# A vision tower of 64 images in a pipeline of steps: the loop of steps written out, and four stages in another order on their engines

## The chip, the cores and the metric

The kernel runs on one core of one Trainium2 chip. The metric is the device time of one execution, in microseconds, median of the runs shown. Engines are TensorE (PE; PEld is its weight load), VectorE (DVE), ScalarE (ACT), GpSimd (POOL) and SyncE (SP), which issues the DMAs here. Each engine works through its own list of instructions in order; semaphores tie the lists together.

## What is computed

Each of 64 images becomes 196 tokens of 192 channels (patches of the image and of four shifted copies, one product), then a causal attention with 12 heads of 16 channels, then a second causal attention with 3 heads ("experts") of 64 channels, weighted by a gate. All is float32.

```python
def reference(x, ...):
    h = _L0_tok_ref(x, L0_tok_W, L0_tok_b)                    # (64, 196, 192)
    h = h + _L0_attn_ref(_layernorm(h, axis=-1), ...)         # 12 heads, causal, relative positions
    h = h + _L0_ffn_ref(_layernorm(h, axis=-1), ...)          # 3 experts, causal, top-2 gate
    return h

# attention: q, k, v = split(x @ w_attn + b_attn)
scores = einsum('bhid,bhjd->bhij', q * scale, k) + einsum('bhid,jd->bhij', q * scale, rel)
y = einsum('bhij,bhjd->bhid', softmax(where(causal, scores, -inf)), v) @ w_proj + b_proj
# experts: e == 0 has a convolution of 3 taps over its queries; then per expert
att = softmax(where(causal, einsum('btd,bsd->bts', qe, ke) * scale, -inf))
out = concat(att @ ve, weighted by the two largest gates) @ Wp + bp
```

## The kernel before

The first 200 us or so make the tokens of all images and write them to `h_tokens` in DRAM. Then a software pipeline runs over the images, one image in and one out per step. Its stages are NEXT (load, layer norm statistics), A (queries, keys, values), B (scores for the row maxima), C (scores again with the maximum subtracted, exponentials, product with the values), DE (projection, residual, second norm, feed-forward queries and keys, their maxima) and F (feed-forward scores, exponentials, output). In one step stage A works on image n, B on n-1, C on n-2, DE on n-3 and F on n-4. The 196 tokens are two blocks of 98 rows, the partitions.

Each engine has a hand-written list of what it does in a step. `steps(eng)` drives the lists: the first eight steps (PRE = 2 turns of QUAD = 4) are written out, then `eng.Fori(PRE, TURNS - 1)` runs a turn of four steps 13 times on that engine, which makes 12 jumps back, and the last eight steps are written out. In the loop the counts that semaphores are compared with are kept in registers. The PSUM tensors X, Y, Z and W are shared by several stages; `BANK_USERS` is the order in which they take turns, and `wait_bank` waits for the user before.

Names that the prediction uses:
- TensorE: `y1` transposes the attention output (`W<-w,yT`, L931), `a1` and `d1` transpose `xn` and `xn2` (L778), `b_group(g)` computes masked scores of three heads into X (`X<-maskn,ident`, `X<-kstack,qstack`), `c_group(g)` into Y (`Y<-qstack,kstack`), `qk_whole` and `qk_sides` are the two halves of the product for queries and keys (`Z<-xnT,tables`; the sides use 64 rows), `cp_whole` and `cp_side` those of the projection (`W<-tables,ynT`), `f1` the feed-forward scores (`Y<-fq,fk` to `Y<-fmT,sel`), `f2` their product with the values (`W<-vf,fprobs`), `e2` transposes `fmparts`, `f3` transposes `comb` (`W<-w,comb`).
- VectorE: `max_b(g)` takes row maxima of a B group (`mxb<-X`), `max_pairs` joins two of them (`mx<-mxb`), `qk_sums` and `qk_rests` make `qksum` and `qkrest` for the three-part bf16 split of queries and keys, `residual_first` and `norm_second_stats` make `h2` and `vare2`, `gate_last` ends the gate, `combine` makes `comb`.
- ScalarE: `highs` and `mids` write parts 0 and 1 of the split, `exp_f` and `exp_c(g)` are exponentials (`fprobs`, `probs`), `apply_second` makes `xn2` (shown as `xn<-h,shift,rstd`), `turned_in` copies transposed tiles out of PSUM, `apply_first` makes the next `xn`.
- GpSimd: `deviation_second` makes `rstd` and `shift` from `vare`, `causal` and `causal_c(g)` clear the masked entries, `lows` writes part 2 of the split (`parts<-qkrest,parts`, L688), `split_b` splits the maxima (`negative`, `mpad`).
- SP: `stacks` copies the parts into `qstack` and `kstack` by twelve DMAs per image, part by part as they are ready; `maxima` copies the row of maxima behind them.

## Time and profile before

| | |
|---|---|
| median of 3 runs | 2063.84 us (2044.25 to 2077.14) |
| profiled execution | 2056.5 us, span 2054.8 us |
| mean granted TensorE clock | 0.901 of 2.4 GHz |
| PE busy | 1813.6 us, 88% |
| PEld busy | 1583.5 us, 77% |
| DVE busy | 1253.7 us, 61% |
| ACT busy | 894.7 us, 43% |
| POOL busy | 887.8 us, 43% |

The span is the time from the first to the last instruction of the profiled execution. Busy times of engines overlap, so their shares don't add up. Matmuls are pipelined and their ends are modelled, so a busy TensorE isn't one at its peak. In rows in order of time, a time in square brackets is how long the engine was idle ahead of the row, and what released it.

### The profile page before, as it was taken

The page shows a single profiled execution, that of the slowest core. Times are in us where ns is not written, and L with a number is a line of the kernel's source. Part 1 is how long each engine was busy: PE and PEld are TensorE (multiplying, and loading weights), DVE is VectorE, ACT ScalarE, POOL GpSimd, SP SyncE. Part 2 cuts the span into 40 slices and gives each one's busy share as a digit, 9 for nine tenths or more (in the row PEclk, how much of TensorE's full clock was granted, in tenths as well). Part 3 has the DMA queues.
Part 4 walks back from the last instruction along what each step waited for, and adds up shares of the span by engine and source line. Part 5 has one row for each costly group of instructions (what it writes and reads, how often), then busy time and mean ns, then how long its engine had stood idle before and what let it go on. Part 6 is the DMA issues. An engine that isn't in the chain of part 4 may idle for free.

```text
span 2054.8 us, 50082 instructions
## 1 busy us (share of the span) xinstructions
PE 1813.6 (88%) x16884; PEld 1583.5 (77%) x16884; DVE 1253.7 (61%) x3943; ACT 894.7 (44%) x2113; POOL 887.8 (43%) x2318
## 2 busy tenths in 40 slices
PE   7999479999898989989898989898989899899987
PEld 7999367878787877878777878787878788777875
DVE  7311346667566656767576757676775567677653
ACT  0000145555354545545454545454544445455542
POOL 2000145555345444545354545454544444455451
PEclk9999679988888888999899989998998879999996
DMA  7777122112121111112121212121211211122110
GB/s 293 248 250 264 50 56 55 49 52 55 38 55 46 49 44 47 54 50 60 38 61 50 55 52 59 47 58 50 55 50 46 55 46 49 44 59 57 50 28 10
DMA packets 149125, 145.32 MB, mean 71 GB/s; under 512 B 19857, under 2 KB 143761, under 8 KB 144529
## 3 DMA queue, kind: packets, MB, share of 16 engines
q1 hardware_dynamic: 134736, 132.40, 21.9%
q10 hardware_dynamic: 14144, 9.64, 1.5%
q8 instruction: 156, 2.56, 0.5%
q14 instruction: 89, 0.72, 0.1%
HBM read 64.00 MB, written 19.27 MB: 41 GB/s over the span
## 4 chain that ended last, share of the span: by engine, by line
issue 31%; PE 24%; POOL 22%; ACT 5%; DVE 5%; POOLq 1%; SPq 1%; DMA 0%; DVEq 0%; ACTq 0%
PE Z L782 8%; POOL probs L673 6%; PE W L782 5%; PE X L782 4%; POOL rstd L654 3%; PE W L855 3%; ACT xn L1114 2%; POOL hr L695 2%; POOL shift L657 2%; POOL h L702 2%; PE W L778 2%; ACT parts L1111 2%; PE Y L782 2%; ACT probs L1128 2%; PE W L931 1%
## 5 line engine op out<-in xcount | busy, mean ns | idle before, releaser
L1128 ACT ACTIVATE probs<-Y 98x490 f32<-98x490 f32 (+1 forms) x512 | 245.8, 532 | 283.1 <-PE Y L782 280.0
L1296 DVE TENSOR_REDUCE mxb<-X 98x5 f32<-98x490 f32 (+1 forms) x512 | 291.9, 612 | 105.2 <-PE X L782 95.6
L654 POOL TENSOR_TENSOR rstd<-vare,mhalf 98x2 f32<-98x2 f32 x128 | 89.8, 701 | 377.9 <-DVE vare L1279 372.0
L673 POOL TENSOR_SCALAR_AFFINE_SELECT probs<-probs 98x294 f32<-98x294 f32 x512 | 217.3, 448 | 0.0
L782 PE MATMUL Y<-qstack,kstack 99*98 99x196 bf16 (+1 forms) x1536 | 162.8, 248 | 48.9 <-ACT fprobs L1120 48.9
L1330 DVE TENSOR_SCALAR conv_t<-fq,convs 64x196 f32<-64x196 f32 x64 | 38.7, 605 | 264.0 <-ACT fq L1114 264.0
L738 POOL TENSOR_TENSOR fnegative<-nought,fmx 98x6 f32<-98x6 f32 x64 | 13.3, 207 | 431.3 <-DVE fmx L1358 431.3
L782 PEld LDWEIGHTS Y<-qstack,kstack 99*98 99x98 bf16 x1536 | 133.1, 140 | 61.6 <-ACT fprobs L1120 59.0
L782 PE MATMUL Z<-xn2T,tables 128*128 128x196 f32 (+1 forms) x768 | 176.3, 412 | 0.2 <-ACT xn2T L1111 0.2
L670 POOL TENSOR_TENSOR hold<-mhalf 98x1 f32<-98x1 f32 x320 | 90.6, 283 | 191.4 <-ACT probs L1128 185.6
L782 PE MATMUL Z<-xnT,tables 128*96 128x196 f32 (+1 forms) x1024 | 171.1, 358 | 0.7 <-ACT xnT L1111 0.7
L782 PE MATMUL X<-maskn,ident 98*98 98x294 bf16 (+2 forms) x704 | 145.4, 297 | 28.9 <-DVE fmx L1358 12.5
L855 PE MATMUL W<-vf,fprobs 98*98 98x65 f32 x1152 | 151.5, 304 | 7.2 <-POOL fprobs L673 2.2
L855 PEld LDWEIGHTS W<-vf,fprobs 98*98 98x98 f32 x1152 | 144.6, 219 | 13.5 <-issue 13.5
L688 POOL TENSOR_TENSOR parts<-qkrest,parts 96x784 bf16<-96x784 f32 x64 | 106.9, 1670 | 102.6 <-ACT parts L1111 102.6
L782 PE MATMUL X<-kstack,qstack 96*98 96x196 bf16 (+1 forms) x1536 | 148.2, 234 | 0.0
L329 PE MATMUL Y<-weff,xts 128*128 128x192 f32 x768 | 132.2, 330 | 15.1 <-DVE weff L404 15.1
L782 PEld LDWEIGHTS Z<-xnT,tables 128*96 128x96 f32 (+1 forms) x1024 | 124.2, 170 | 26.4 <-issue 17.1
L782 PEld LDWEIGHTS Z<-xn2T,tables 128*128 128x128 f32 (+1 forms) x768 | 134.2, 229 | 8.3 <-issue 1.0
L329 PEld LDWEIGHTS Y<-weff,xts 128*128 128x128 f32 x768 | 127.7, 193 | 15.1 <-DVE weff L404 15.1
L782 PEld LDWEIGHTS X<-kstack,qstack 96*98 96x98 bf16 x1536 | 137.5, 130 | 2.3
L782 PE MATMUL W<-tables,xn2T 128*98 128x224 f32 (+1 forms) x512 | 134.1, 389 | 0.0
(157 smaller groups left out, 4078.1 us busy)
## 6 DMA issues: line engine op xcount, KB each, us to landing
qstack<-parts SPq DMA_DIRECT2D x384, 73.5 KB, 2.7
kstack<-parts SPq DMA_DIRECT2D x384, 73.5 KB, 2.7
xts<-xt SPq DMA_DIRECT2D x24, 1152.0 KB, 5.5
ha<-h_tokens SPq DMA_DIRECT2D x64, 147.0 KB
hr<-h_tokens SPq DMA_DIRECT2D x64, 147.0 KB
out<-res SPq DMA_DIRECT2D x64, 147.0 KB
h_tokens<-hos ACTq DMA_DIRECT2D x96, 96.0 KB, 3.7
xts<-xe SPq DMA_DIRECT2D x8, 1152.0 KB, 5.4
```

The source lines that it names most:

```text
L329: mm = nc.tensor.matmul(to, x[:, c, n], weff[:, variant(rc, cc, c), :], start=(c == 0), stop=(c == CHUNKS - 1))
L654: o.mark(nc.gpsimd.tensor_tensor(r[:, :], var[:, :], mhalf[:, :], ALU.pow))
L657: nc.gpsimd.tensor_tensor(to[:, :], to[:, :], r[:, :], ALU.mult).then_inc(sem[done], 1)
L670: nc.gpsimd.tensor_tensor(hold[:, n:n + 1], mhalf[:, 0:1], mhalf[:, 1:2], ALU.subtract)
L673: nc.gpsimd.affine_select(out=own_blocks, in_=own_blocks, compare_op=ALU.is_ge, fill=0.0, base=0, pattern=[[0, E], [1, TB]], channel_multi ...
L688: nc.gpsimd.tensor_tensor(parts[:, k, 2, :], qkrest[:, :], parts[:, k, 1, :], ALU.subtract).then_inc(sem["qk_lo"], 1)
L695: nc.gpsimd.tensor_tensor(flat(hr[:, k]), flat(hr[:, k]), flat(projbias[:, :, :]), ALU.add).then_inc(sem["hr_ready"], 1)
L702: nc.gpsimd.tensor_tensor(flat(h2[:, k]), flat(h2[:, k]), w128[0:TB, C128["wpb"]], ALU.add).then_inc(sem["h2b_ready"], 1)
L782: return nc.tensor.matmul(to, stationary, moving, start=start, stop=stop, skip_group_check=True)
L855: mm = nc.tensor.matmul(to, fprobs[:, bank, col:col + TB], vf[:, k, kb, e, :], start=(kb == 0), stop=(kb == b))
L1128: nc.scalar.activation(probs[:, g, bank, 0:USED[bank]], Y[0:TB, bank, 0:USED[bank]], ACT.Exp).then_inc(sem["cexp"], 1)
L1296: nc.vector.tensor_reduce(mxb[:, g, 5 * bank:5 * bank + blocks], X[0:TB, bank, 0:blocks * TB].rearrange("p (n j) -> p n j", n=blocks), AX_ ...
```

## The change

The steps are no longer driven by a loop: `steps()` yields all 68 steps as written-out code on every engine, and the tests for register values go. Four lists of a step are put in another order:
- TensorE: `c_group(0)` goes ahead of `b_group(0)`; `qk_sides` goes from ahead of the second halves of projection and values to behind `f1`; `d1` goes from behind `b_group(3)` to ahead of it.
- ScalarE: `highs` goes from ahead of `values_a` to behind `apply_second`; `xn2T` is copied ahead of `mids`.
- VectorE: `qk_sums` goes from ahead of `residual_first` to behind `max_b(2)`; `gate_last` goes ahead of `qk_rests`.
- GpSimd: `lows` goes from ahead of `causal_c(2)` to behind `split_b`.

```diff
-def steps(eng):
-
-    for i in range(PRE):
-        for u in range(QUAD):
-            yield Step(i, u)
-    with eng.Fori(PRE, TURNS - 1) as i:
-        for u in range(QUAD):
-            yield Step(i, u)
-    for u in range(QUAD + LAST):
-        yield Step(TURNS - 1 + u // QUAD, u % QUAD)
+def steps():
+
+    for n in range(IMAGES + LAST):
+        yield Step(n // QUAD, n % QUAD)
...
@@ pool
                         causal(st, F, fprobs, "fexp", "fmasked")
-                    if full[A]:
-                        lows(st)
                     if full[C]:
                         causal_c(st, 2)
                     if full[B]:
                         split_b(st)
+                    if full[A]:
+                        lows(st)
...
@@ pe
                     if full[A]:
                         a1(st)
+                    if full[C]:
+                        c_group(st, 0)
                     if full[B]:
                         b_group(st, 0)
-                    if full[C]:
-                        c_group(st, 0)
...
                     if full[DE]:
                         cp_whole(st)
-                    if full[A]:
-                        qk_sides()
                     for b in range(2):
...
                     if full[F]:
                         f1(st)
+                    if full[A]:
+                        qk_sides()
                     if full[B]:
                         b_group(st, 2)
                     if full[C]:
                         c_group(st, 2)
+                    if full[DE]:
+                        d1(st)
                     if full[B]:
                         b_group(st, 3)
-                    if full[DE]:
-                        d1(st)
...
@@ act
                     if full[A]:
-                        highs(st)
                         values_a(st)
                     if full[F]:
                         exp_f(st)
                     if full[DE]:
                         apply_second(st)
+                    if full[A]:
+                        highs(st)
                     if full[C]:
                         exp_c(st, 2)
+                    if full[DE]:
+                        turned_in(st, DE, W[:, 0], "xn2T_ps", "xn2T_ready", xn2T)
                     if full[A]:
                         mids(st)
-                    if full[DE]:
-                        turned_in(st, DE, W[:, 0], "xn2T_ps", "xn2T_ready", xn2T)
...
@@ dve
                     if full[F]:
                         gate_top(st)
-                    if full[A]:
-                        qk_sums(st)
                     if full[DE]:
                         residual_first(st)
                         norm_second_stats(st)
                     if full[B]:
                         max_b(st, 2)
                     if full[A]:
-                        qk_rests(st)
+                        qk_sums(st)
                     if full[F]:
                         gate_last(st)
+                    if full[A]:
+                        qk_rests(st)
```

TensorE, from the end of the third C group (`Y<-qstack,kstack`) over the fourth B group (masks and X) to `f2`. Before:

```order
413 L782 MATMUL Y<-qstack,kstack 98x98
414 L782 MATMUL X<-maskn,ident 98x3x98
415 L782 MATMUL X<-maskn,ident 98x294
416 L782 MATMUL X<-kstack,qstack 98x196
417 L782 MATMUL X<-kstack,qstack 98x98
418 L782 MATMUL X<-kstack,qstack 98x196
419 L782 MATMUL X<-kstack,qstack 98x98
420 L782 MATMUL X<-kstack,qstack 98x196
421 L782 MATMUL X<-kstack,qstack 98x98
422 L778 MATMUL W<-w,xn 128x98 x4
423 L855 MATMUL W<-vf,fprobs 98x65 x9
```

and now:

```order
408 L775 MATMUL Y<-qstack,kstack 98x98
409 L771 MATMUL W<-w,xn 128x98 x4
410 L775 MATMUL X<-maskn,ident 98x3x98
411 L775 MATMUL X<-maskn,ident 98x294
412 L775 MATMUL X<-kstack,qstack 98x196
413 L775 MATMUL X<-kstack,qstack 98x98
414 L775 MATMUL X<-kstack,qstack 98x196
415 L775 MATMUL X<-kstack,qstack 98x98
416 L775 MATMUL X<-kstack,qstack 98x196
417 L775 MATMUL X<-kstack,qstack 98x98
418 L848 MATMUL W<-vf,fprobs 98x65 x9
```

The transposes of `xn2` (`W<-w,xn`) stood behind the group and now stand ahead of it.

VectorE, from the sums behind `gate_top` to the fourth group of maxima (`mxb` is a group of maxima, `h<-W,hr` the residual). Before:

```order
253 L1310 TENSOR_TENSOR qksum<-Z,tables 96x784
254 L1457 TENSOR_TENSOR h<-W,hr 98x384
255 L1271 BN_STATS stat<-h 98x6 x2
256 L1275 MEMSET vare 98x2
257 L1277 BN_AGGR mv<-stat 98x2 x2
258 L1279 TENSOR_SCALAR vare<-mv 98x2
259 L1296 TENSOR_REDUCE mxb<-X 98x5
260 L1296 TENSOR_REDUCE mxb<-X 98x4
261 L1320 TENSOR_TENSOR qkrest<-qksum,parts 96x784
262 L1408 TENSOR_SCALAR gate<-gs 98x2
```

and now, from the aggregation of the statistics (`mv`, behind the residual) to `qkrest`:

```order
255 L1269 MEMSET vare 98x2
256 L1271 BN_AGGR mv<-stat 98x2 x2
257 L1273 TENSOR_SCALAR vare<-mv 98x2
258 L1290 TENSOR_REDUCE mxb<-X 98x5
259 L1290 TENSOR_REDUCE mxb<-X 98x4
260 L1304 TENSOR_TENSOR qksum<-Z,tables 96x784
261 L1402 TENSOR_SCALAR gate<-gs 98x2
262 L1406 TENSOR_TENSOR gate<-gate 98x6
263 L1408 TENSOR_REDUCE gs<-gate 98x2
264 L1410 RECIPROCAL gs<-gs 98x2
265 L1412 TENSOR_TENSOR wexp<-gate,gs 98x6
266 L1314 TENSOR_TENSOR qkrest<-qksum,parts 96x784
```

`qksum` stood ahead of the residual and now stands behind the third group of maxima; `qkrest` stood directly behind that group and now comes behind `qksum` and the end of the gate.

GpSimd, from behind the mask of `fprobs` to the split of the maxima. Before:

```order
145 L688 TENSOR_TENSOR parts<-qkrest,parts 96x784
146 L670 TENSOR_TENSOR hold<-mhalf 98x1
147 L673 AFFINE_SELECT probs<-probs 98x3x98
148 L673 AFFINE_SELECT probs<-probs 98x294
149 L725 TENSOR_TENSOR negative<-nought,mxb 98x4
150 L727 TENSOR_TENSOR negative<-nought,mxb 98x4x2
151 L729 TENSOR_TENSOR negative<-nought,mx 98x12
152 L710 TENSOR_TENSOR mpad<-negative,nought 98x2x12
153 L712 TENSOR_TENSOR mrest<-negative,mpad 98x24
154 L714 TENSOR_TENSOR mpad<-mrest,nought 98x2x12
155 L716 TENSOR_TENSOR mpad<-mrest,mpad 98x2x12
```

and now:

```order
145 L663 TENSOR_TENSOR hold<-mhalf 98x1
146 L666 AFFINE_SELECT probs<-probs 98x3x98
147 L666 AFFINE_SELECT probs<-probs 98x294
148 L718 TENSOR_TENSOR negative<-nought,mxb 98x4
149 L720 TENSOR_TENSOR negative<-nought,mxb 98x4x2
150 L722 TENSOR_TENSOR negative<-nought,mx 98x12
151 L703 TENSOR_TENSOR mpad<-negative,nought 98x2x12
152 L705 TENSOR_TENSOR mrest<-negative,mpad 98x24
153 L707 TENSOR_TENSOR mpad<-mrest,nought 98x2x12
154 L709 TENSOR_TENSOR mpad<-mrest,mpad 98x2x12
155 L681 TENSOR_TENSOR parts<-qkrest,parts 96x784
```

`parts<-qkrest,parts` (`lows`) stood first and now stands behind the last `mpad`.

## Rows read from the trace of the kernel before

**Rows 1.** the page's row of the granted TensorE clock, 40 slices of the span, in tenths.

```profile
PEclk9999679988888888999899989998998879999996
```

**Rows 2.** VectorE in order of time: start us, us, line, operation, count.

```profile
328.26 0.56 DVE L1468 TENSOR_TENSOR res<-W,h 98x384 f32<-98x384 f32 x1
...
1963.94 0.56 DVE L1468 TENSOR_TENSOR res<-W,h 98x384 f32<-98x384 f32 x1
```

**Rows 3.** stretches: us, busy us of the engines, PEclk, DMA share, GB/s.

```profile
954.70:978.80 24.10, 22.70 (x247) 19.38 (x247) 19.21 (x59) 13.87 (x33) 13.70 (x36) 1.00 0.22 59
978.80:1015.00 36.20, 28.77 (x243) 25.08 (x242) 17.47 (x60) 13.95 (x34) 13.72 (x36) 0.76 0.15 40
998.40:1002.40 4.00, 1.49 (x17) 1.16 (x15) 3.79 (x14) 2.46 (x7) 2.77 (x6) 0.99 0.29 75
1009.20:1091.00 81.80, 75.67 (x830) 63.99 (x828) 60.21 (x184) 45.56 (x110) 42.18 (x110) 1.00 0.20 54
572.30:579.10 6.80, 6.80 (x33) 6.53 (x34) 3.09 (x6) 2.92 (x6) 5.64 (x15) 0.50 0.35 92
```

**Rows 4.** waits of the whole span: us in total, times, longest.

```profile
PEld W L931 <- issue: 65.8, 26, 3.1
```

**Rows 5.** TensorE in order of time, two steps of the loop.

```profile
931.38 0.86 PE L931 MATMUL W<-w,yT 128*98 128x128 f32 x6
...
942.61 0.59 PE L782 MATMUL Y<-qstack,kstack 99*98 99x196 bf16 x6 [0.63 <-ACT fprobs L1120]
...
944.46 0.53 PE L778 MATMUL W<-w,xn 98*128 98x98 f32 x4 [0.34 <-ACT xn L1114]
...
949.09 0.50 PE L778 MATMUL W<-w,comb 98*128 98x98 f32 x4
...
999.76 0.59 PE L782 MATMUL Y<-qstack,kstack 99*98 99x196 bf16 x6 [1.31 <-ACT fprobs L1120]
...
1002.38 0.89 PE L778 MATMUL W<-w,xn 98*128 98x98 f32 x4 [1.20 <-ACT xn L1114]
```

**Rows 6.** TensorE and its weight loads, a written-out step.

```profile
1860.37 0.84 PE L931 MATMUL W<-w,yT 128*98 128x128 f32 x6
...
1861.74 0.45 PE L782 MATMUL X<-maskn,ident 98*98 98x294 bf16 x2 [0.20 <-DVE fmx L1358]
...
1867.36 0.58 PEld L782 LDWEIGHTS Z<-xnT,tables 64*96 64x96 f32 x8 [0.25 <-issue]
...
1868.59 0.32 PE L782 MATMUL W<-tables,ynT 64*98 64x192 f32 x1
...
1874.22 0.53 PE L778 MATMUL W<-w,xn 98*128 98x98 f32 x4 [1.20 <-ACT xn L1114]
```

**Rows 7.** VectorE, a step of the loop and the written-out one.

```profile
939.41 0.97 DVE L1310 TENSOR_TENSOR qksum<-Z,tables 96x784 f32<-96x784 f32 x1 [0.25 <-PE Z L782]
...
946.26 1.49 DVE L1303 TENSOR_TENSOR mx<-mxb 98x12 f32<-98x12 f32 x1
...
1869.29 0.54 DVE L1457 TENSOR_TENSOR h<-W,hr 98x384 f32<-98x384 f32 x1
...
1870.90 0.17 DVE L1279 TENSOR_SCALAR vare<-mv 98x2 f32<-98x2 f32 x1
...
1872.04 0.96 DVE L1320 TENSOR_TENSOR qkrest<-qksum,parts 96x784 f32<-96x784 f32 x1
```

**Rows 8.** GpSimd, the same two steps.

```profile
943.10 0.20 POOL L657 TENSOR_TENSOR shift<-shift,rstd 98x2 f32<-98x2 f32 x1
...
946.05 1.67 POOL L688 TENSOR_TENSOR parts<-qkrest,parts 96x784 bf16<-96x784 f32 x1 [1.09 <-ACT parts L1111]
...
1872.09 0.97 POOL L657 TENSOR_TENSOR shift<-shift,rstd 98x2 f32<-98x2 f32 x1
```

**Rows 9.** SP's DMA issues in order of time, and from the page: KB, us to landing.

```profile
1876.30 1.24 SPq L613 DMA_DIRECT2D qstack<-parts  x2
...
kstack<-parts SPq DMA_DIRECT2D x384, 73.5 KB, 2.7
```

More of the change, by code:

```diff
@@ L86 @@
 QUAD = 4
-PRE = 2
 TURNS = IMAGES // QUAD
@@ L125, in active @@
     def active(self, stage):
-        return not isinstance(self.i, int) or 0 <= QUAD * self.i + self.u - stage < IMAGES
+        return 0 <= self.image(stage) < IMAGES
     def image(self, stage):
@@ L144, in wait @@
         n = self.image(stage + back)
-        if isinstance(n, int) and (n < 0 or n >= IMAGES):
+        if not 0 <= n < IMAGES:
             return
@@ L155, in wait_bank @@
             n = self.image(stage + back)
-            if not isinstance(n, int) or 0 <= n < IMAGES:
+            if 0 <= n < IMAGES:
                 eng.wait_ge(sem[counter], n * COUNTS[counter] + count)
                 return
-def steps(eng):
-    for i in range(PRE):
-        for u in range(QUAD):
-            yield Step(i, u)
-    with eng.Fori(PRE, TURNS - 1) as i:
-        for u in range(QUAD):
-            yield Step(i, u)
-    for u in range(QUAD + LAST):
-        yield Step(TURNS - 1 + u // QUAD, u % QUAD)
+def steps():
+    for n in range(IMAGES + LAST):
+        yield Step(n // QUAD, n % QUAD)
 class Order:
@@ L627, in _ @@
                 load_h(Step(0, -1))
-                for st in steps(sp):
+                for st in steps():
                     if st.active(NEXT):
@@ L683, in lows @@
                     n = st.image(A + 2)
-                    if not isinstance(n, int) or n >= 0:
+                    if n >= 0:
                         pool.wait_ge(stack_in[st.slot(A + 2, QUAD)], st.turn(A + 2) * 192 + 192)
@@ L743, in _ @@
                 deviation_first(Step(0, -1))
-                for st in steps(pool):
+                for st in steps():
                     full = {stage: st.active(stage) for stage in (NEXT, A, B, C, DE, F)}
@@ L1038, in e2 @@
                     mm.then_inc(sem["fmT_ps"], 1)
-                for st in steps(pe):
+                for st in steps():
                     full = {stage: st.active(stage) for stage in (A, B, C, DE, F)}
@@ L1183, in highs @@
                     n = st.image(A + 2)
-                    if not isinstance(n, int) or n >= 0:
+                    if n >= 0:
                         act.wait_ge(stack_in[st.slot(A + 2, QUAD)], st.turn(A + 2) * 192 + 192)
@@ L1196, in max_rows @@
                     n = st.image(B + 2)
-                    if not isinstance(n, int) or n >= 0:
+                    if n >= 0:
                         act.wait_ge(mrow_in[st.slot(B + 2, QUAD)], st.turn(B + 2) * 16 + 16)
@@ L1217, in _ @@
                 apply_first(Step(0, -1))
-                for st in steps(act):
+                for st in steps():
                     full = {stage: st.active(stage) for stage in (NEXT, A, B, C, DE, F)}
@@ L1462, in residual_last @@
                     n = st.image(F + 2)
-                    if not isinstance(n, int) or n >= 0:
+                    if n >= 0:
                         dve.wait_ge(res_out[k], st.pair(F + 2) * 16 + 16)
@@ L1471, in _ @@
                 norm_first_stats(Step(0, -1))
-                for st in steps(dve):
+                for st in steps():
                     full = {stage: st.active(stage) for stage in (NEXT, A, B, C, DE, F)}
```

## The prediction

> **What bounds the kernel now.** I read the page's clock row first, then the output row of each step for the time of a step, then stretches with the granted clock, then one step in order of time on each engine. TensorE's clock is below 9 tenths in 17 of 40 slices [rows 1]. The last vector operation of a step writes `res`; its starts for steps 4 and 63 are 328.26 and 1963.94 us, so 59 full steps take 1635.7 us, 27.7 us each [rows 2]. 91 us of drain follow. That is long against what a step can be: the stretch 954.70 to 978.80 is one whole step at 1.00 of the clock (2.4 GHz), 24.1 us, with TensorE busy 22.70 and VectorE 19.21 [rows 3]. TensorE sets the pace, and 3.6 us per step go elsewhere, to two places.
>
> One is the loop's back edge. From 978.80 to 1015.00 a step takes 36.2 us at a mean clock of 0.76 [rows 3]. TensorE stands still inside `y1` (L931), with "issue" as the releaser, twice in such a step: its weight loads wait there 65.8 us in 26 waits [rows 4], about 5 us in each of the 12 steps that come after a jump back. The rest of the 12.1 us over a 24.1 us step is half-speed clock and engines that start late.
>
> The other is the clock inside ordinary steps. In a loop step at 2.4 GHz TensorE waits 0.63 us for the feed-forward exponentials ahead of the third score group, and 0.34 us for `xn2` one B group later [rows 5]. After such a pair it falls at 572.3 to 1.2 GHz for 6.8 us, which costs 3.4; after others it doesn't: from 1009.2 to 1091.0 the clock stays at 1.00, over three steps long [rows 3]. After a pair of 1.31 and 1.20 it fell too: the transposes at 1002.38 took 0.89 us for 0.53 [rows 5]. Between the two, behind the wait of 1.31 us alone, it was still granted 0.99 (998.4 to 1002.4) [rows 3].
>
> **Writing the steps out.** The Fori loop of the image pipeline goes on every engine, with its register arithmetic. Its 12 back edges go. Taking 36 us for a step with one (36.2 is the row), those hold 432 us and the other 47 steps share 1204, 25.6 each: this part alone is worth 12 x 10.4 = 125 us. The cost is more code to fetch. The first eight steps and the last eight are written out already; 26 waits at L931 are two for each of 12 jumps and two more, so there is next to none in straight code, and I take nothing for it. The Trainium skill, Runtime: NRT & Kernel Launch, section Instruction fetch mechanics, says that prefetch runs only straight ahead and that a taken branch to code outside the two loaded blocks stalls; by that rule too the waits go with the branch.
>
> Written-out code has a cost of its own in the old order. GpSimd's `shift` took 0.20 us in the loop step (943.10) and 0.97 in the written-out one (1872.09) [rows 8], where VectorE's `qkrest` had started 0.05 us earlier, at 1872.04 [rows 7]; `xn2` came late, and TensorE waited 1.20 instead of 0.34 [rows 5, 6]. The old order written out would have some 0.8 us more of wait in every step. The skill, SBUF — State Buffer, section Who interferes with whom, has the rule: a VectorE instruction with two SBUF inputs and a GpSimd one that reads SBUF want one port, and whichever starts first holds it for its whole length. The trace agrees (0.97 against 0.20).
>
> **The moves, in one written-out step at 2.4 GHz.** I walk the step of rows 6 with the new order; `y1` starts at 1860.37.
> - C's first score group goes ahead of B's. TensorE waits 0.20 us for `fmx` before B's mask [rows 6]; the C group fills that. The next that may wait is `e2`, on GpSimd's chain from the same `fmx`, so I book 0.1 of the 0.20.
> - `qk_sides` leaves its place ahead of the projection's second halves: 0.57 us, from its first weight load at 1867.36 to that of the next products [rows 6]. The projection's last product now ends at 1868.59 + 0.32 = 1868.91 [rows 6]; new 0.67 earlier, 1868.24.
> - VectorE does the residual at once, as `qk_sums` no longer stands ahead: 1868.27. From residual to `vare` takes 1869.29 to 1871.07, 1.78 [rows 7]: 1870.05. GpSimd ends `shift` 1.22 after that when nothing blocks it (1872.09 + 0.20 - 1871.07 [rows 7, 8]); VectorE is in a maximum over PSUM then, and `qkrest` comes 2.5 us later: 1871.27. From the end of `shift` over ScalarE's two `xn` to `d1` it is 1.16 now (1873.06 to 1874.22 [rows 6, 8]): `d1` can start at 1872.43.
> - `f1` is 0.67 earlier. The 0.63 wait for its exponentials is covered: `qk_sides` puts 0.57 into it, and ScalarE no longer has `highs` right ahead of the exponentials. With that cover gone the 0.63 would be back.
> - Late next is `d1`, which now stands ahead of the fourth B group. TensorE is through the C group at about 1871.3 and waits 1.1 us, until 1872.43.
> - From `d1` to `f3` are 4.63 us now (944.46 to 949.09 [rows 5]), plus the B group moved into it, 0.65 (from the C group at 942.61 to `d1` are 1.85 us, 0.34 of them wait; C and B group share the rest, so 0.75 at most), less 0.1 that `f2` waits now: `f3` at 1877.6, 17.2 after `y1`. In the loop step it is 949.09 - 931.38 = 17.7 [rows 5]. **0.5 us per step** saved: 23.6 for 24.1.
> - VectorE must have `comb` by then. In the loop step it works without a pause from `qksum` at 939.41 until `comb`, which `f3` at 949.09 takes up: 9.68 [rows 5, 7]. Less residual and statistics (1.78) it is 7.9 from the maxima of group 3, which can start at 1870.84. `mx` took 1.49 us of it, because GpSimd's `lows` ran from 946.05 to 947.72 [rows 7, 8]; `lows` now stands behind `split_b`, which waits for `mx`, so they can't meet, and I take 0.2 (as small as the other operations on 12 columns). 1870.84 + 7.9 - 1.3 = 1877.4, 0.2 ahead of need. If `mx` still cost 1.49, `f3` would slip to 1878.7 and the step be 24.7: the upper bound. The lower: `d1` without a wait, 22.7 (the busy time).
> - SP: `highs` comes 3.5 us later, and behind it twelve stack copies of 0.62 us to issue and 2.7 to land [rows 9], then the row of maxima. They start at about 1873.8 and are out at 1881.3, landed by 1884.0; the first groups that read them start 1 us later. `lows` also stands ahead of GpSimd's last mask, which ends by 1881, 1 us before its products. Both are covered; a cover short by 1 us makes the step 24.6 too.
>
> **The clock then.** Two waits become one, of 1.1 us. The nearest rows: 1.31 alone brought no fall within its stretch, the pair of .63 and .34 does at times, 1.31 and 1.20 does [rows 3, 5]. I take the single one: the clock stays at 2.4 GHz. With small losses, 23.7 us per step.
>
> **The sum**, against the profiled span of 2054.8: 59 x 23.7 = 1398 for 1636, 238 us less; start-up and drain stay. That is 1817, and 1819 for the whole execution (2056.5 now, 1.7 more than the span). The median of the runs is 7 us above that execution and they spread over 33. I forecast 1820.
>
> **Rivals.**
> - *The clock falls in about half of the steps.* For it: `d1` at 1002.38 stood behind 1.20 us, and mine is 1.1. Then 23.7 + 1.7 = 25.4 per step, 59 x 25.4 = 1499: 1920 us.
> - *It falls for 6.8 us in every step*, as at 572.3: 23.7 + 3.4 = 27.1, 1599: 2020 us. Against it: three steps in a row escaped in the old order. Only the stalls at the jumps would be won.
> - *Slower.* The one lump before `d1` pulls the clock down for over 10 us in each step, as the jump's stall does now (0.76 over 36.2 us is 17 us at half clock [rows 3]): 23.7 + 5.1 = 28.8, 59 x 28.8 = 1699: 2120 us. It decides from 27.7 - 23.7 = 4.0 us lost per step, 8 us at 1.2 GHz.
> - *A cover fails* (stack copies, `mx`, last mask), clock high: 24.6, 1872 us.
> - *Straight code is not what stalls least*: "issue" waits spread over it, one of 2.5 us per step and engine would give 26.2, 1965 us. Against it: the written-out steps of now.
>
> **Chances.** Forecast case (1800 to 1850) 0.50; a failed cover 0.13; clock falling in some steps (1870 to 1970) 0.22; in all steps 0.06; fetch stalls 0.03; slower 0.03; under 1800, if `d1` waits less, 0.03. The range 1795 to 1950 leaves out less than 2 in 10. A difference of 2%, 2023 against the median, is about what a measurement of this kernel tells from no change: 0.92 faster, 0.05 within, 0.03 slower.
>
> **What would show it.** Right: no "issue" waits in `y1`; no wait of TensorE for `fprobs`; one wait for `xn2` of about 1.1 us per step; `mx` and `shift` at 0.2 us in nearly all steps; clock at 9 tenths or more from 300 us on; 23.7 us from `res` to `res`. Wrong: the clock still at 8 tenths in mid-run; TensorE waiting for `comb`, the stacks or the masks; "issue" waits in straight code.

## The result, and the profile after

The changed kernel takes 1833.77 us, median of 4 runs (1831.67 to 1839.47), beside 2068.11 for the kernel before (2044.25 to 2077.14): a ratio of 0.8905, 95% interval 0.8824 to 0.8987. Forecast were 1820 us and a range of 1795 to 1950. The profiled execution took 1834.38 us with a span of 1832.1.

The page's clock row, which answers to [rows 1]:

```profile
PEclk9999868999999999999999999999999999999986
```

Five slices are under 9 tenths, three in the start-up and two in the drain; 17 were before. The output row of each step (VectorE in order of time: start us, us, line, operation), as [rows 2]:

```profile
330.25 0.56 DVE L1462 TENSOR_TENSOR res<-W,h 98x384 f32<-98x384 f32 x1
...
1736.77 0.56 DVE L1462 TENSOR_TENSOR res<-W,h 98x384 f32<-98x384 f32 x1
```

59 steps in 1406.5 us are 23.84 us each, for 27.72 before. Nearly all are 23.8; the longest is 24.1. Stretches (us, busy us of the engines, PEclk, DMA share, GB/s), one step and then all from 300.6 us to the last full step, as [rows 3]:

```profile
1189.00:1212.80 23.80, 22.47 (x247) 19.41 (x245) 17.74 (x59) 13.98 (x34) 13.07 (x36) 1.00 0.22 59
...
300.60:1747.90 1447.30, 1363.58 (x14863) 1176.07 (x14861) 1077.19 (x3515) 846.52 (x1998) 792.28 (x2180) 1.00 0.22 59
```

TensorE is busy 22.47 of 23.80 us and is granted the full clock throughout. VectorE's busy time per step fell from 19.21 to 17.74, 1.3 of it by `mx`. TensorE's waits that carry the steps, and those of the `y1` weight loads (us in total, times, longest), as [rows 4]:

```profile
PE W L771 <- ACT xn L1107: 62.5, 64, 2.3
PE W L924 <- ACT yT L1104: 27.3, 62, 1.0
```

```profile
PEld W L924 <- issue: 36.0, 62, 1.3
```

The 65.8 us in 26 waits before were stalls of up to 3.1 us behind the jumps. These 36.0 in 62 are 0.56 in each step, ahead of the first transpose, and are the wait for `yT` as the weight load has it: once `yT` is early (kernel e9 below) 1.3 us are left. One step on TensorE, as [rows 5, 6]:

```profile
1213.39 0.83 PE L924 MATMUL W<-w,yT 128*98 128x128 f32 x6 [0.42 <-ACT yT L1104]
...
1222.15 0.91 PE L775 MATMUL Z<-xnT,tables 64*96 64x196 f32 x8
...
1223.67 0.55 PE L775 MATMUL Y<-qstack,kstack 99*98 99x196 bf16 x6
1225.13 0.53 PE L771 MATMUL W<-w,xn 98*128 98x98 f32 x4 [0.91 <-ACT xn L1107]
...
1230.23 0.50 PE L771 MATMUL W<-w,comb 98*128 98x98 f32 x4
...
1237.20 0.83 PE L924 MATMUL W<-w,yT 128*98 128x128 f32 x6 [0.42 <-ACT yT L1104]
```

The waits for `fmx` and `fprobs` are gone, the one for `xn2` is 0.91 us ahead of `d1`, and there is a new one of 0.42 us ahead of `y1`. `comb` is taken up 16.84 us after `y1`; the next `y1` comes 6.97 later. VectorE and GpSimd, from `qkrest` of one step to its last convolution operation, as [rows 7, 8]:

```profile
1203.11 0.97 DVE L1314 TENSOR_TENSOR qkrest<-qksum,parts 96x784 f32<-96x784 f32 x1 [0.17 <-ACT parts L1104]
...
1205.16 0.17 DVE L1297 TENSOR_TENSOR mx<-mxb 98x12 f32<-98x12 f32 x1
...
1208.77 0.71 DVE L1324 TENSOR_SCALAR conv_t<-fq,convs 64x196 f32<-64x196 f32 x1 [2.53 <-ACT fq L1107]
1209.51 0.48 DVE L1327 SCALAR_TENSOR_TENSOR conv_t<-fq,convs,conv_t 64x195 f32<-64x195 f32 x1
1210.02 1.06 DVE L1331 SCALAR_TENSOR_TENSOR fq<-fq,convs,conv_t 64x196 f32<-64x196 f32 x1
```

```profile
1199.95 0.19 POOL L650 TENSOR_TENSOR shift<-shift,rstd 98x2 f32<-98x2 f32 x1
...
1207.15 1.67 POOL L681 TENSOR_TENSOR parts<-qkrest,parts 96x784 bf16<-96x784 f32 x1
...
1208.92 0.86 POOL L666 TENSOR_SCALAR_AFFINE_SELECT probs<-probs 98x294 f32<-98x294 f32 x2
1209.75 1.12 POOL L695 TENSOR_TENSOR h<-h,w 98x384 f32<-98x384 f32 x1
```

`mx` and `shift` are short in every step. What `lows` (1207.15 to 1208.82) no longer does to `mx` it does, with what GpSimd has queued behind it, to the convolution of the queries: 2.25 us for three operations that take 0.37, 0.41 and 0.42 where nothing meets them. In the step of [rows 5] before the change they took 1.83 already, as the first of them met GpSimd's `h<-h,w`:

```profile
951.44 1.00 DVE L1330 TENSOR_SCALAR conv_t<-fq,convs 64x196 f32<-64x196 f32 x1 [2.57 <-ACT fq L1114]
```

```profile
951.32 1.00 POOL L702 TENSOR_TENSOR h<-h,w 98x384 f32<-98x384 f32 x1
```

So the new place of `lows` adds 0.42 us to that step's figure. The gate's first part, its exponential on ScalarE and `yT` behind that follow: ScalarE's `gate` waits 132.0 us over the run (85.0 before), and TensorE waits ahead of `y1`.

### The profile page after: what moved, and what is told of

The parts are those of the page before. It is cut to its first block, busy times and chain, and to the rows that moved or that the text cites. A ratio compares the mean times of both kernels' runs of the same rounds, so it can differ in the third digit from the quotient of the medians.

```text
span 1832.1 us, 46825 instructions
## 1 busy us (share of the span) xinstructions
PE 1671.4 (91%) x16884; PEld 1463.8 (80%) x16884; DVE 1213.8 (66%) x3943; ACT 899.1 (49%) x2113; POOL 848.0 (46%) x2318
## 4 chain that ended last, share of the span: by engine, by line
PE 50%; DVE 18%; ACT 8%; issue 5%; POOL 4%; DVEq 0%; POOLq 0%; ACTq 0%
PE Z L775 12%; PE W L775 12%; PE X L775 7%; PE W L848 6%; PE W L771 4%; PE Y L775 4%; DVE fq L1331 4%; ACT xn L1107 3%; PE W L924 3%; DVE conv_t L1324 2%; POOL rstd L647 2%; ACT yT L1104 2%; DVE stat L1265 2%; DVE h L1451 2%; ACT fq L1107 2%
## 5 line engine op out<-in xcount | busy, mean ns | idle before, releaser
L663 POOL TENSOR_TENSOR hold<-mhalf 98x1 f32<-98x1 f32 x320 | 61.8, 193 | 287.0 <-ACT probs L1121 282.6
L775 PE MATMUL Z<-xnT,tables 128*96 128x196 f32 (+1 forms) x1024 | 164.1, 346 | 0.7 <-ACT xnT L1104 0.7
L775 PE MATMUL Y<-qstack,kstack 99*98 99x196 bf16 (+1 forms) x1536 | 146.3, 231 | 8.4 <-DMA qstack<-mT 4.8
L775 PE MATMUL Z<-xn2T,tables 128*128 128x196 f32 (+1 forms) x768 | 142.5, 358 | 0.0
L775 PEld LDWEIGHTS Y<-qstack,kstack 99*98 99x98 bf16 x1536 | 119.2, 126 | 12.6 <-DMA qstack<-mT 5.1
L775 PE MATMUL W<-tables,xn2T 128*98 128x224 f32 (+1 forms) x512 | 120.0, 356 | 0.0
L848 PE MATMUL W<-vf,fprobs 98*98 98x65 f32 x1152 | 116.5, 258 | 2.2 <-POOL fprobs L666 2.2
L775 PE MATMUL W<-tables,xnT 128*98 128x192 f32 (+1 forms) x512 | 112.2, 341 | 0.0
L848 PEld LDWEIGHTS W<-vf,fprobs 98*98 98x98 f32 x1152 | 110.2, 174 | 2.4 <-issue 2.4
L775 PEld LDWEIGHTS Z<-xn2T,tables 128*128 128x128 f32 (+1 forms) x768 | 105.2, 192 | 8.7 <-issue 0.2
```

What stands on the lines that cost most here:

```text
L663: nc.gpsimd.tensor_tensor(hold[:, n:n + 1], mhalf[:, 0:1], mhalf[:, 1:2], ALU.subtract)
L775: return nc.tensor.matmul(to, stationary, moving, start=start, stop=stop, skip_group_check=True)
L848: mm = nc.tensor.matmul(to, fprobs[:, bank, col:col + TB], vf[:, k, kb, e, :], start=(kb == 0), stop=(kb == b))
```

## The experiments

All twelve kernels were timed in three rounds. The kernel before spread widely beside them (2026 to 2135 us), each of the others by 12 us at most, so they are compared by their medians; a ratio in brackets is to the kernel before in the same round, with its 95% interval; a step is the mean of the 59 from `res` to `res`.

| kernel | us | per step |
|---|---|---|
| before | 2068 | 27.72 |
| changed | 1834 | 23.84 |
| e1 old order, written out | 1955 | 25.96 |
| e2 new order, looped | 1979 | 26.28 |
| e12 e1 with `lows` late | 1959 | 25.98 |
| e4 changed, `lows` back | 1961 | 25.96 |
| e10 changed, VectorE's part back | 2242 | 30.72 |
| e11 changed, `qk_sides` and `d1` back | 1817 | 23.63 |
| e5 changed, `d1` back | 1831 | 23.84 |
| e3 changed, `sums_out` first | 1830 | 23.92 |
| e6 changed, `qk_sums` ahead of `max_b(2)` | 1820 | 23.66 |
| e7 e5 and e6 | 1821 | 23.71 |
| e8 e3, e5, e6 and a new step end | 1799 | 23.36 |
| e9 e8 with `d1` left ahead | 1799 | 23.31 |

**The two halves of the change.** e1 is the kernel before with

```diff
-    with eng.Fori(PRE, TURNS - 1) as i:
+    for n in range(IMAGES + LAST):
+        yield Step(n // QUAD, n % QUAD)
```

> The order of before on every engine, all 68 steps written out. Theory A (the back edges cost some 10 us each, but in written-out code qkrest starts ahead of shift in every step, as in the step at 1860): the straight steps 60 to 63 of before took 25.8, 27.7, 25.3 and 25.8 us; at 26.2 the 59 full steps are 1546 instead of 1636, so about 1965 us, with two waits of TensorE (0.69 and 1.20) in nearly every step and a clock still at 8 tenths in places. Rival B (the loop is the whole gain): 1835 to 1850 us, no different from the changed kernel. Rival C (the loop costs little by itself): above 2020.

It took 1955.43 us (ratio 0.9545, 0.9446 to 0.9643). The stalls are gone, 1.5 us of "issue" in 2 waits of the `y1` weight loads for 65.8 in 26. The clock falls are not. The full steps have 34 of them, 157 us at half speed in all (45 and 314 us before), and the clock row shows a trace of them in mid-run,

```profile
PEclk9999779898899899999999999989999899999986
```

and a step shows why, in the views of GpSimd and of TensorE:

```profile
1203.51 0.97 POOL L651 TENSOR_TENSOR shift<-shift,rstd 98x2 f32<-98x2 f32 x1
```

```profile
1203.03 0.59 PE L776 MATMUL Y<-qstack,kstack 99*98 99x196 bf16 x6 [0.68 <-ACT fprobs L1114]
1205.65 0.53 PE L772 MATMUL W<-w,xn 98*128 98x98 f32 x4 [1.20 <-ACT xn L1108]
```

`qkrest` starts on VectorE at 1203.47, 0.04 us ahead of `shift`. 59 of the 64 second norms have that long `shift`, 22 had before. The time is 10 us under the 1965 that was expected of this case.

e2 is the changed kernel with the loop of four steps put back on every engine.

> The new order on every engine, but in the loop of before (8 steps, 13 turns of 4, 8 steps). If back edges and order add up: 1834 + 12 x 11 = 1966 us, issue waits of 5 us in y1 in 12 steps, the clock high in the steps without one. If the order alone gives nothing: 2060. If the loss at an edge depends on the order (less to restart), under 1930.

1978.74 us (0.9676, 0.9579 to 0.9773). The stall is there in full,

```profile
PE W L931 <- issue: 62.9, 24, 3.2
```

and a step with it takes 31 to 35.5 us; `mx` and `shift` are short in all steps. The time is 13 us over what was expected if back edges and order simply add up. So the loop alone is worth 1.77 us per step in the old order and 2.44 in the new one, the order alone 1.44 in the loop and 2.12 in straight code. Neither half is the gain by itself. By these profiled executions the two together give 0.67 per step, 40 us, more than their sum; but that difference hangs on the kernel before, and with its runs from 2026 to 2077 us it comes to anything from 74 down to 23.

**The parts of the order.** e4 is the changed kernel with

```diff
@@ pool
+                    if full[A]:
+                        lows(st)
                     if full[C]:
                         causal_c(st, 2)
                     if full[B]:
                         split_b(st)
-                    if full[A]:
-                        lows(st)
```

> The changed kernel with lows back ahead of causal_c(2) on GpSimd. lows runs for 1.67 us from about mid-qkrest, 1204.1 to 1205.8 on the scale of the changed kernel. Theory (one port): mx on VectorE, now 173 ns at 1205.16, is held until lows ends, so about 0.7 us, comb and f3 come 0.5 us later; against it conv_t no longer meets the last mask late and bias_last, which wins back up to 0.6 at the end of the step. Net within 0.3 us per step: 1825 to 1852, mx at 600 to 900 ns. Rival (mx takes long for another reason than the port): mx stays at 173 ns. Rival: the full 1.3 us of the old mx returns, 24.9 per step and a falling clock, above 1895.

1961.26 us: the forecast of 1825 to 1852 misses, and it is the other theory's full price, and more. The view of `mx` (ns min/median/max):

```profile
L1297 DVE TENSOR_TENSOR mx<-mxb x64: 174/1674/1679, 252.8 to 1879.4; 98x12 f32<-98x12 f32 x64
```

GpSimd's `lows` and `mx` start at 1205.97 and 1205.99, since `lows` waits for ScalarE's middle part, which is ready just when the last maxima are. `mx` ends with `lows`, `comb` is late, and TensorE waits for it, 1.53 us in each full step:

```profile
1205.97 1.67 POOL L681 TENSOR_TENSOR parts<-qkrest,parts 96x784 bf16<-96x784 f32 x1 [4.05 <-ACT parts L1104]
```

```profile
1205.99 1.67 DVE L1297 TENSOR_TENSOR mx<-mxb 98x12 f32<-98x12 f32 x1
```

```profile
PE W L771 <- DVE comb L1443: 93.4, 61, 1.5
```

A step without a fall is 25.5 us, and 7 falls make it 25.96. Each of the 7 starts less than 2.2 us after one of these waits.

e12 makes the same move alone, in e1.

```diff
@@ pool
-                    if full[A]:
-                        lows(st)
...
                         split_b(st)
+                    if full[A]:
+                        lows(st)
```

> The old order written out, with one part of the change alone: lows behind split_b. The median of mx is already short there (174 ns); what goes is the meeting of lows with the small operations of the gate, what stays is shift behind qkrest (0.97 us in the steps looked at), and the waits for fprobs and xn2. Theory A (the moves are worth something together, and one alone little): 25.6 to 26.0 us per step, 1930 to 1960 us (1955 without the move). Rival (most of the new order's gain is this one move, since undoing it alone in the changed kernel cost 128 us): under 25 us per step, under 1895 us.

1959.2 us, no gain. In straight code with the old order `mx` is over 0.5 us in 4 of 64 cases only, and the pair of waits stays:

```profile
1198.31 0.59 PE L776 MATMUL Y<-qstack,kstack 99*98 99x196 bf16 x6 [0.69 <-ACT fprobs L1114]
1200.93 0.89 PE L772 MATMUL W<-w,xn 98*128 98x98 f32 x4 [1.20 <-ACT xn L1108]
```

The transposes took 0.89 us here for 0.53: the clock had fallen. This is what was expected. So a move worth 128 us when it is undone in one order is worth nothing when it is made in the other.

e10 undoes VectorE's part of the change, both moves of it.

```diff
@@ dve
+                    if full[A]:
+                        qk_sums(st)
                     if full[DE]:
                         residual_first(st)
                         norm_second_stats(st)
                     if full[B]:
                         max_b(st, 2)
                     if full[A]:
-                        qk_sums(st)
+                        qk_rests(st)
                     if full[F]:
                         gate_last(st)
-                    if full[A]:
-                        qk_rests(st)
```

> The changed kernel with VectorE's part alone undone: qk_sums ahead of the residual and qk_rests ahead of gate_last, as before. On TensorE qk_sides now stands behind f1, so the sums can only start some 2 us after the residual is ready. Theory A (the moves on VectorE and on TensorE belong together): the residual waits behind the sums, d1 comes some 3 us later, 26.8 us per step or more, and with clock falls 2000 to 2200 us, so no better than the old order written out. Rival (each move pays for itself): this one is worth only the 1 us of the sums, at most 0.9 per step, 1840 to 1890 us.

2241.84 us (1.0901, 1.0852 to 1.095), 30.7 in each full step, of the expected kind and above the expected 2000 to 2200. VectorE, then TensorE:

```profile
1266.98 0.97 DVE L1304 TENSOR_TENSOR qksum<-Z,tables 96x784 f32<-96x784 f32 x1 [2.48 <-PE Z L775]
1267.87 0.54 DVE L1451 TENSOR_TENSOR h<-W,hr 98x384 f32<-98x384 f32 x1
```

```profile
1272.02 0.89 PE L771 MATMUL W<-w,xn 98*128 98x98 f32 x4 [4.01 <-ACT xn L1107]
```

and the stretch behind that wait:

```profile
1270.00:1280.20 10.20, 8.18 (x44) 8.01 (x45) 4.74 (x14) 5.54 (x11) 6.49 (x20) 0.50 0.27 74
```

The residual stands behind sums that TensorE now delivers late, `d1` waits 4.01 us, and the clock halves for 10.2 us in every step. It is the prediction's rival "slower", brought about by leaving one part of the change out.

e11 undoes two of TensorE's moves.

```diff
@@ pe
                         cp_whole(st)
+                    if full[A]:
+                        qk_sides()
...
                         f1(st)
-                    if full[A]:
-                        qk_sides()
...
-                    if full[DE]:
-                        d1(st)
                     if full[B]:
                         b_group(st, 3)
+                    if full[DE]:
+                        d1(st)
```

> The changed kernel with two of TensorE's moves undone: qk_sides back ahead of the side products, d1 back behind the fourth B group; VectorE, ScalarE and GpSimd keep the new order. My sum priced qk_sides at 0.57 us per step ahead of the residual, and the cover of the wait for fprobs at up to 0.63. Theory A (those two prices hold, no clock falls as lows and mx stay apart): 24.1 to 24.5 us per step, 1850 to 1880 us. Rival (the wait for fprobs returns and, together with the one for xn2, brings the clock falls back): 25 us per step or more, 1905 us and over, with the clock under 0.95.

1816.99 us (1815.15 to 1820.4), 17 faster than the change as made. The waits of TensorE in one step:

```profile
1191.79 0.59 PE L775 MATMUL Y<-qstack,kstack 99*98 99x196 bf16 x6 [0.41 <-ACT fprobs L1113]
1192.61 0.45 PE L775 MATMUL X<-maskn,ident 98*98 98x294 bf16 x2 [0.23 <-DVE mxb L1290]
1193.64 0.53 PE L771 MATMUL W<-w,xn 98*128 98x98 f32 x4 [0.19 <-ACT xn L1107]
1204.77 0.83 PE L924 MATMUL W<-w,yT 128*98 128x128 f32 x6 [0.27 <-ACT yT L1104]
```

They sum to 1.10 us, for 0.91 and 0.42 in the changed kernel, and the clock never falls. Both theories put this kernel slower and both miss. e5, below, has `d1` in the same place and differs in `qk_sides` alone. Ahead of `comb` its waits add up to the same, 0.84 us for 0.83 here. The 0.2 us lies behind `comb`, where the convolution takes 2.09 us for 2.26 and the wait for `yT` is shorter by as much.

**The wait for `xn2`.** e5 moves `d1` alone back behind `b_group(3)`.

```diff
-                    if full[DE]:
-                        d1(st)
                     if full[B]:
                         b_group(st, 3)
+                    if full[DE]:
+                        d1(st)
```

> The changed kernel with d1 back behind the fourth B group on TensorE, nothing else. Its 0.91 us wait for xn2 shrinks to about 0.3. Theory: comb on VectorE (ready at 1206.24, taken by f3 at 1206.39 in the changed kernel) does not move, since its chain starts at the third B group, so f3 keeps its place and waits instead: 23.8 us per step, 1830 to 1840 us. Rival (TensorE alone sets the step): 0.5 us less, 23.3, 1804.

1830.69 us and the same 23.84 per step. The time is the expected one, the wait isn't where it was expected, ahead of `comb`. The fourth B group cannot cover the wait, as it has one of its own:

```profile
1201.49 0.45 PE L775 MATMUL X<-maskn,ident 98*98 98x294 bf16 x2 [0.84 <-DVE mxb L1290]
```

It takes X, which is free only when VectorE has taken the third group's maxima, and those stand behind the residual and its statistics. Both waits end with the same VectorE work.

**The end of a step.** e3 puts `sums_out` (which makes `yT`) ahead of the gate's exponential on ScalarE.

```diff
@@ act
-                        gate_exp(st, DE, 2, 1, "gmax_in", "gexp")
...
                         sums_out(st)
+                        gate_exp(st, DE, 2, 1, "gmax_in", "gexp")
```

> The changed kernel with one edit: ScalarE copies the attention sums (yT) ahead of the gate's exponential at the end of a step instead of behind it. In the changed kernel TensorE waits 0.40 us for yT ahead of y1 in each step, and yT waits for the gate's chain on VectorE. Theory: this wait goes. Next late is e2 (fmparts from fmx) and y2 (yn), which follow fmx, so only 0.13 of the 0.40 comes back: 23.7 us per step, 1826 us. Rival: the whole 0.40 comes back, 59 x 0.4 = 24 us, 1810. Rival: the wait was slack, 1834.

1830.21 us, between the expected 1826 and the 1834 of the rival with slack. The wait ahead of `y1` is gone, and `e2` waits for `fmparts` in its place, so that only 0.07 us per step comes back: its steps are 23.77 but for two clock falls. Both falls come early in the run, behind waits for `xn2` of 1.65 and 1.63 us. The second:

```profile
418.64 0.53 PE L771 MATMUL W<-w,xn 98*128 98x98 f32 x4 [1.63 <-ACT xn L1107]
```

```profile
419.80:426.60 6.80, 6.80 (x35) 6.50 (x34) 3.10 (x7) 3.64 (x8) 5.24 (x15) 0.50 0.34 91
```

e6 puts `qk_sums` ahead of the third group of maxima.

```diff
@@ dve
-                    if full[B]:
-                        max_b(st, 2)
                     if full[A]:
                         qk_sums(st)
+                    if full[B]:
+                        max_b(st, 2)
```

> The changed kernel with qk_sums ahead of the third group of maxima instead of behind it, in 1.1 us in which VectorE now waits for that group. comb is ready about 0.85 us earlier. Theory: TensorE works without a pause from d1 to f3, and d1 waits for xn2, which is not moved: 23.8 per step, 1830 to 1840 us. Rival (VectorE sets the step): 0.5 less or more, 1804 or lower.

1819.6 us, 10 better than expected: `mx`, `comb` and `lows` are all earlier, of the three convolution operations one is still long (1.04 us for 0.41), and the wait ahead of `y1` is 2.6 us over the whole run for 27.3.

e7 is both.

```diff
@@ pe: d1 behind b_group(3), as in e5
@@ dve: qk_sums ahead of max_b(2), as in e6
```

> Both edits at once: d1 behind the fourth B group and qk_sums ahead of the third maxima. Theory (the two paths to f3 are equally long, so each alone gives nothing): 0.5 us per step, 23.35, 59 x 0.47 = 28 us, 1806. Rival (the parts add up to nothing, the limit is at the end of the step): 1834.

1820.98 us, a miss: the B group's wait is 0.98 per step (64.5 us in 65), since the maxima that free X now stand behind the sums too.

e8 adds to e7 the exponential of e3, and on TensorE

```diff
@@ pe: qk_whole ahead of the transposes y2 and e2
+                    if full[A]:
+                        qk_whole(st)
...
-                    if full[A]:
-                        qk_whole(st)
```

> The two edits before, and the end of the step mended: ScalarE copies yT ahead of the gate's exponential, and TensorE does y2 and e2 behind qk_whole instead of ahead, so that neither yn nor fmparts is waited for. Theory: a further 0.2 to 0.3 us per step, 23.1, about 1792. Rival (GpSimd's chain, or the later ynT and fmT on ScalarE, hold the projection): no better than the two alone, 1806, or worse.

1799.01 us (0.8828, 0.874 to 0.8915), 23.36 per step, between the 1792 expected and the rival's 1806. The edits on ScalarE and on TensorE were not timed apart here. e9 is the same with `d1` left ahead of the fourth B group.

```diff
@@ pe: e8 without
-                    if full[DE]:
-                        d1(st)
                     if full[B]:
                         b_group(st, 3)
+                    if full[DE]:
+                        d1(st)
```

> The changed kernel with qk_sums ahead of max_b(2) and the new end of a step (gate sums first on ScalarE, y2 and e2 behind qk_whole), but with d1 left ahead of the fourth B group. Moving d1 behind that group gave nothing by itself (23.84 us per step both times) and nothing with qk_sums ahead (23.71 against 23.66); so the version before this one (23.36 per step, 1799 us) should owe nothing to it. Theory A (the move of d1 is neutral, the waits for xn2 and for mxb replace each other): 23.3 to 23.4 us per step, 1795 to 1802 us. Rival (with the new end of a step the move of d1 does pay): 23.6 per step or more, 1812 to 1820 us.

1798.63 us (0.8744, 0.8702 to 0.8787), 23.31 per step, as expected, the fastest with e8, 35 us under the changed kernel. One wait of TensorE is left in a step:

```profile
1200.95 0.53 PE L771 MATMUL W<-w,xn 98*128 98x98 f32 x4 [0.91 <-ACT xn L1107]
```

## Why the prediction was right, and where its terms were not

**Back edges.** Right in kind, off in size. 125 us were booked. Undone in the changed kernel (e2) they are worth 144, 59 times 2.44: 109 as the excess of the 12 steps with a jump over the other 47, and 35 because those are 24.44 us each for 23.84. In the old order (e1) they are worth 104. In the kernel before, the 12 steps with a jump are 35.4 us each and the other 47 are 25.76 (36 and 25.6 were booked), which is 116 us. Written out, all steps are 25.96, 0.2 more, which takes back 12: nearly all have the collision of `shift` with `qkrest` that the prediction read from [rows 7, 8]. Its 0.8 us per step shows where the clock stays up, at 25.3 us for 24.1 to 24.7 in the loop. Straight code has no stall of its own. The Trainium skill, Runtime: NRT & Kernel Launch, section Instruction fetch mechanics, ties the stall to the taken branch; e1 and e2 agree.

**C's first group ahead of B's.** The wait for `fmx` is gone and none came at `e2`. It was not undone by itself, so its worth stays open, and so does that of the two moves on ScalarE.

**The clock.** Right in kind: the wait for `xn2` is 0.91 us per step, where 1.1 was forecast, and there is no fall from 300.6 to 1747.9 us. It isn't the only wait, as the 0.42 ahead of `y1` was not foreseen. The pair of 0.68 and 1.20 in e1 does bring falls, 34 in 59 steps. The forecast took the single wait as the nearest row; that choice held, with less room than it seemed: e3 falls behind both of its waits of 1.6 us, e4 behind 7 of some 60 of 1.53. The rival on the slower side came about in e10: 4.01 us, 10.2 us at half clock in every step, 30.7 per step where it had been priced at 28.8. What a wait between 1.65 and 4 us does in every step, no run shows.

**From `y1` to `comb`.** 17.2 us were forecast, 16.84 came. The residual starts 7.57 us after `y1` (1220.96; 7.90 forecast) and all behind it is as much earlier. That is no gain of the order, but the other side of the wait ahead of `y1`: where `yT` is early and `y1` doesn't wait (e3), the residual starts 7.91 us after `y1` and `comb` is taken up 17.18 after it, in the median step, as forecast. `mx` at 0.17 is what makes it hold: the upper bound for it, 24.7 us per step, was too low, as e4 has 25.5 without a fall.

**What earned it.** Here the prediction gave a right sum to wrong items. It credited `qk_sides` with 0.57 us ahead of the residual and with the cover of 0.63 for `fprobs`. With `qk_sides` and `d1` back in their old places (e11) the step is 0.2 shorter. The 0.57 only made TensorE reach its next wait sooner: `comb` is taken up 16.81 us after `y1` in e11 and 16.84 in the changed kernel. VectorE's part is the one with weight, 6.9 us per step as e10 undoes it, though e10 keeps `qk_sides` late, which makes the sums late: in the old order, with `qk_sides` early, the same VectorE order stood at 25.96 in all (e1). So a late `qk_sides` needs the residual ahead of the sums. The reverse doesn't hold: e11 has the residual first and `qk_sides` early, and is faster than the change as made. What VectorE's part is worth with `qk_sides` early was not run. e12 at 25.98 and e11 at 23.63 differ in it, but also in `c_group(0)` and in the two moves on ScalarE.

**From `comb` to the next `y1`: the step that failed.** The prediction kept the 6.4 us of [rows 5] (24.1 less 17.7) without looking at what `lows` would meet in its new place; it only asked whether it still met `mx` and the last mask. It came to 6.97. In that step of [rows 5] itself it is 6.49, as the next `y1` shows:

```profile
955.58 0.86 PE L931 MATMUL W<-w,yT 128*98 128x128 f32 x6
```

What came on top is for the most part the longer convolution. In all kernels its first operation starts 2.35 to 2.38 us after `comb` is taken up. Where the gate's exponential stands ahead of `yT` on ScalarE, in medians of the full steps (us):

| kernel | the three operations | wait for `yT` | `comb` to `y1` |
|---|---|---|---|
| e6 | 1.83 | none | 6.56 |
| e4 | 1.85 | none | 6.60 |
| e7 | 2.01 | 0.18 | 6.74 |
| e11 | 2.09 | 0.26 | 6.82 |
| changed | 2.26 | 0.43 | 6.99 |

What the convolution takes above some 1.8 us reaches TensorE in full, and e4, which differs from the changed kernel only in the place of `lows`, shows that this place is the cause. Where nothing meets the convolution, as in e10 with 1.20, it is 6.48, so some 0.6 us of VectorE's time is free here. And where `yT` no longer stands behind the gate (e8 and e9), it is 6.49 again. The Trainium skill, SBUF — State Buffer, section Who interferes with whom, has the rule that was left unused here: a VectorE instruction with two SBUF inputs and a GpSimd one that reads SBUF exclude each other. The trace agrees: the last convolution operation has two, starts 0.27 us behind GpSimd's `h<-h,w`, takes 1.06 us for 0.42 and ends 0.21 us after it. `comb`, whose one input is PSUM, runs beside the `mpad` operations in its usual 0.56. But 0.6 us was lost to `h<-h,w` before the change too, by the first operation. New are the 0.34 us of the first operation, which now starts as `lows` ends, and 0.07 of the second.

**The sum.** 59 steps at 23.84 for 23.7 are 8 us; the first `res` is 2 us later, and from the last full step to the end it is 95.3 us for 90.9, 4 us. That is 1832 for the 1817 forecast. The small error per step is the difference of 0.4 us less before `comb` and 0.6 more behind it. As the wait ahead of `y1` stands in both, they were bound to cancel in good part; that `qk_sides`, booked as a gain of 0.57, was a loss of no more than 0.2 is luck. The covers of SP, the masks and the stacks held: TensorE has no wait for any of them in a full step.

## What to carry to other kernels

Price a moved instruction in its new place against everything that the other engine runs there, not only against the neighbour it is moved away from: `lows` left `mx` and met the convolution. And don't credit moves one by one when they share a chain: undone one part at a time they were worth -17 us (e11), next to nothing (e5), 128 (e4) and 408 (e10), and the one that was made by itself (e12) nothing. Before a wait is covered with other work, look for the wait that the covering work has itself; e5 swapped 0.9 us for 0.84.

## What the runs showed of the hardware

- A jump back over this body of four steps costs TensorE about 5 us of standing still, two waits of up to 3.2 us, and a step with one takes 31 to 37.5 us for 24; the same instructions written out 68 times show none of it.
- With `lows` and `mx` starting 0.02 us apart, an operation on 12 columns takes 1.67 us for 0.17, which is the length of `lows`. With the starts 0.04 us apart the other way, `shift` takes 0.97 for 0.20, the length of `qkrest`. Whichever is second waits for all of the first.
- The convolution's first operation, a `TENSOR_SCALAR` with a single tensor input in SBUF, is held up as well: 1.00 us for 0.37 beside `h<-h,w` in the kernel before, and 0.71 when it starts 0.05 us ahead of the end of `lows`, with GpSimd's `hold` next. In e11, where `lows` has ended 0.09 us before it and `hold` is still running, it takes 0.55. In e7 it starts 0.06 us ahead of `h<-h,w` by the trace and still takes 1.18, so at such distances the recorded starts don't tell which of two holds the other up. GpSimd's mask isn't what delays it, as in e6 it starts while one is running and takes its usual time (below). That `lows` and `hold` are is argued from the times, as no run moves `hold`.

```profile
1220.81 0.84 POOL L666 TENSOR_SCALAR_AFFINE_SELECT probs<-probs 98x294 f32<-98x294 f32 x2
```

```profile
1221.48 0.37 DVE L1324 TENSOR_SCALAR conv_t<-fq,convs 64x196 f32<-64x196 f32 x1 [3.37 <-ACT fq L1107]
```

- Waits of 0.84 to 0.98 us, one in each step at an even distance, brought no fall of the clock in the steady steps of e5, e7, e8, e9 and the changed kernel; e5, e7 and the changed kernel have a second, shorter one ahead of `y1`. Of some 60 waits of 1.53 us, one per step, 7 did (e4), and so did those of 1.65 and 1.63 (e3), while one of 1.44 did not (e9). Waits of 0.7 and 1.2 us some two microseconds apart did in some steps and not in others; 4.01 us did in every one. What decides in between stays open.
